# Routing turns in another order, unread activation splits dropped, waits for the last store moved, and weight preparation behind the first statistics

### What does this kernel compute?

```python
x = x + 0.5 * ffn(layernorm(x))
x = x + attn(layernorm(x))
x = x + 0.5 * ffn(layernorm(x))

def ffn(x):                                  # E = 15 experts, TOPK = 3, F = 256, FS = 512
    scores = softmax(x @ gate_w.T)
    topk_w, topk_idx = top_k(scores, 3)      # weights normalised to 1, comb is their (T, E) table
    h = einsum('td,efd->etf', x, fc1_w) + fc1_b
    xh, g = h[..., :F], h[..., F:]
    a = gelu(g) * xh * geglu_mult
    y = einsum('etd,te->td', einsum('etf,edf->etd', a, fc2_w) + fc2_b, comb)
    hs = x @ s_fc1_w.T + s_fc1_b             # the shared expert, for every row
    ys = (gelu(hs[..., FS:]) * hs[..., :FS] * s_geglu_mult) @ s_fc2_w.T + s_fc2_b
    return y + ys

def attn(x):                                 # in front of the recurrence: token shift, five mixes
    low = tanh((x + delta * mu_x) @ W_x1)    # delta = previous row - this row
    r, k, v, w, g = projections of x + delta * (low @ W_x2 + x_bias)
    S = exp(w_t) * S + k_t v_t ; o_t = r_t S + bonus      # step by step over the 4096 rows
    return (groupnorm(o) * gn_w + gn_b) * silu(g) @ W_o
```

### What does the change do?

Four things are changed. In the turns of `route`, ScalarE's `x_high` and VectorE's `x_low` for the next chunk, and VectorE's routing step of the turn, now stand ahead of the split of activation piece 0. In the first turn of `experts` the splits `a_high` and `a_low` of blocks 0 to 7 are left out. The wait for the landing of the last stores of `route` moves from the end of its ScalarE list into `experts`, ahead of GpSimd's first indirect DMA and VectorE's first `w2_low`. In the attention, the centring of the weights of v moves behind VectorE's first reciprocal, and the scaled head sums behind GpSimd's first offset.

```diff
+WHOLE = U - 2
@@ phase_experts
-                route(tag, x_src, w1, w2, sums)
-                experts(tag, w1, w2, sums)
+                s_out = route(tag, x_src, w1, w2, sums)
+                experts(tag, w1, w2, sums, s_out)
@@ route, vector: turn
-                            if f:
+                            if f > 1:
                                 a_low(c, f - 1)
-                            elif c:
+                            elif f == 0 and c:
                                 a_low(c - 1, KFS - 1)
                             if f < len(between):
                                 between[f]()
-                            if f == 1 and c + 1 < NC:
-                                x_low(c + 1)
+                            if f == 1:
+                                if c + 1 < NC:
+                                    x_low(c + 1)
+                                a_low(c, 0)
@@ route, scalar: turn
+                            if f == 1 and c + 1 < NC:
+                                x_high(c + 1)
                             if f:
                                 a_high(c, f - 1)
                             elif c:
                                 a_high(c - 1, KFS - 1)
-                            if f == 1 and c + 1 < NC:
-                                x_high(c + 1)
@@ route, scalar: end
                     store(NC - 1)
-                    act.wait_ge(s_out, 16 * NC)
@@ experts, gpsimd
+                        if b == 0:
+                            pool.wait_ge(s_out, 16 * NC)
@@ experts, scalar: gelu and turn
-                        after(act, s_alo, b - 1)
+                        after(act, s_alo, b - 1 - WHOLE)
...
-                            if not first or q >= 1:
+                            if not first or q >= U - 1:
                                 a_high(*at(h, q, -1))
@@ experts, vector: a_low, w2_low and turn
-                        dve.wait_ge(s_ahi, b + 1)
+                        dve.wait_ge(s_ahi, b + 1 - WHOLE)
...
                     def w2_low(e):
+                        if e == 0:
+                            dve.wait_ge(s_out, 16 * NC)
...
-                            if not first or q >= 1:
+                            if not first or q >= U - 1:
                                 a_low(*at(h, q, -1))
@@ experts, tensor: fc2
-                        pe.wait_ge(s_alo, b + 1)
+                        pe.wait_ge(s_alo, b + 1 - WHOLE)
@@ attention, gpsimd: from x_sum to offset
+                    def offset(n):
+                        pool.wait_ge(S["rs"], n + 1)
+                        after(pool, S["y"], n)
+                        pool.tensor_tensor(nb[:, :], nm[:, :], rs[:, :], ALU.mult).then_inc(S["nb"], 1)
                         if n == 0:
                             pool.wait_ge(S["w"], 16 * 16)
                             pool.tensor_scalar(uhead[:, :], headsum[:, HS:HS + P], uk[:, 0:1], None,
                                                ALU.mult).then_inc(S["cst"], 1)
@@ attention, vector
+                    def centre_wv():
+                        dve.wait_ge(S["w"], 16 * 16)
+                        wv_h = wv[:, :, :].rearrange("p k (h v) -> p (k h) v", v=DV)
+                        ch.link(dve.tensor_reduce(wvm[:, :], wv_h, AX, ALU.add))
+                        ch.link(dve.tensor_scalar(wvm[:, :], wvm[:, :], 1.0 / DV, None, ALU.mult))
+                        dve.tensor_tensor(wv_h, wv_h, bcast(wvm[:, :], 2, DV), ALU.subtract).then_inc(S["pre"], 1)
+
                     def scale(n):
                         dve.wait_ge(S["sd"], n + 1)
                         after(dve, S["y"], n)
                         dve.reciprocal(rs[:, :], sd[:, :]).then_inc(S["rs"], 1)
+                        if n == 0:
+                            centre_wv()
@@ attention, vector: ahead of the loop over body (the same five lines)
-                    dve.wait_ge(S["w"], 16 * 16)
...
```

More of the change, by code:

```diff
@@ L829, in _, with experts @@
                     fc2(NC - 1)
-        def experts(tag, w1, w2, sums):
+            return s_out
+        def experts(tag, w1, w2, sums, s_out):
             def s(n):
@@ L1278, in x_sum @@
                                                ALU.mult).then_inc(S["cst"], 1)
[L1280 to L1283, removed]
                     def mixed(n, i, k):
```

### What did one profiled run look like?

The page is one execution under the profiler, slowest core; times in us unless marked ns, Lnnn a source line. Parts: engine busy times, 40 slices in busy tenths (PEclk is TensorE's granted clock), DMA queues, the critical chain, the costliest instruction groups (busy, mean ns, idle before and its releaser), DMA issues. The chain is left out here.

```text
span 1558.5 us, 31658 instructions
## 1 busy us (share of the span) xinstructions
PE 1348.6 (87%) x9010; PEld 1088.2 (70%) x9011; DVE 1028.5 (66%) x2564; ACT 911.0 (58%) x2020; POOL 898.7 (58%) x744
## 2 busy tenths in 40 slices
PE   4988959999999558999999997469898799999991
PEld 3777858999999523454454554247777699999991
DVE  6646528666666436899899989276663576666661
ACT  6523348888888435555555545174333788888880
POOL 3477605555555535687788877226773255555553
PEclk9999979999999868899999999689999899999996
DMA  9545735666566530002211100236455456655556
GB/s 287 170 164 208 269 108 89 99 100 101 97 101 101 97 101 26 29 14 69 68 55 40 43 28 27 70 121 204 162 172 206 124 95 103 98 98 99 93 93 118
DMA packets 143880, 169.35 MB, mean 109 GB/s; under 512 B 21831, under 2 KB 128334, under 8 KB 142702
## 3 DMA queue, kind: packets, MB, share of 16 engines
q0 software_dynamic: 41808, 61.42, 22.3%
q1 hardware_dynamic: 93534, 98.44, 20.5%
q10 hardware_dynamic: 8448, 8.39, 1.5%
HBM read 92.28 MB, written 85.06 MB: 114 GB/s over the span
## 5 line engine op out<-in xcount | busy, mean ns | idle before, releaser
L1046 PE MATMUL m_eph<-m_exT,m_ew1s 128*128 128x128 f32 x3520 | 433.6, 277 | 2.2 <-ACT m_ew1s L914 1.4
L1046 PEld LDWEIGHTS m_eph<-m_exT,m_ew1s 128*128 128x128 f32 x3520 | 413.7, 193 | 5.4 <-issue 3.3
L895 POOL DMA_INDIRECT sum_scratch<-m_ey,m_esidx x110 | 173.5, 1577 | 173.1 <-DVE m_esidx L973 103.6
L373 POOL DMA_INDIRECT xg_scratch<-m_xg,m_pos x192 | 197.1, 1027 | 96.0 <-issue 77.0
L914 ACT ACTIVATE m_ew1s<-m_w 128x1028 f32 x220 | 233.8, 1063 | 20.1 <-issue 10.6
L981 DVE SCALAR_TENSOR_TENSOR m_eaT<-m_eph,m_ew1s,m_eaT 128x128 f32<-128x128 f32 x440 | 134.0, 346 | 126.5 <-ACT m_eaT L932 125.2
L775 PE MATMUL m_ph<-m_xTs,m_ws1s 128*128 128x512 f32 x768 | 188.0, 402 | 20.1 <-DVE m_aT L564 20.1
L1067 PE MATMUL m_epy<-m_ew2s,m_eaTs 128*128 x1224 | 195.6, 295 | 2.4 <-DVE m_ey L1003 1.3
L932 ACT ACTIVATE m_eaT<-m_eph,m_ew1s 128x128 f32<-128x128 f32 x440 | 137.8, 366 | 93.6 <-PE m_eph L1046 91.8
L1314 POOL TENSOR_TENSOR t_P<-t_S,t_rT 128x512 f32<-128x512 f32 x128 | 161.5, 1279 | 45.7 <-DVE t_S L1414 41.3
L775 PEld LDWEIGHTS m_ph<-m_xTs,m_ws1s 128*128 128x128 f32 x768 | 146.5, 194 | 55.1 <-DVE m_xTs L552 22.9
(11 more groups left out here) (218 smaller groups left out, 2188.7 us busy)
## 6 DMA issues: line engine op xcount, KB each, us to landing
m_exg<-xg_scratch SPq DMA_DIRECT2D x220, 136.0 KB, 2.3
m_w<-in_fc_wT SPq DMA_DIRECT2D x30, 512.0 KB, 6.2
t_part<-sum_scratch SPq DMA_DIRECT2D x16, 512.0 KB, 5.6
m_w<-in_fc_wT SPq DMA_DIRECT2D x30, 256.0 KB, 6.8
m_xg<-in_x SPq DMA_DIRECT2D x8, 512.0 KB, 7.4
sum_scratch<-m_xr ACTq DMA_DIRECT2D x8, 512.0 KB, 5.0
x_scratch<-t_x SPq DMA_DIRECT2D x8, 512.0 KB, 3.0
t_xr<-x_scratch SPq DMA_DIRECT2D x8, 512.0 KB, 3.9
```

Source lines behind the costliest of these rows:

```text
L373: pool.indirect_dma_start(out=xg_dram[:, :], out_offset=bass.IndirectOffsetOnAxis(ap=idx, axis=0), in_=rows, in_offset=None).then_inc(s_sc ...
L895: pool.indirect_dma_start(out=sums[b % 2][:, :], out_offset=bass.IndirectOffsetOnAxis(ap=sidx[b % R][:, 0:1], axis=0), in_=y[b % R][:, :], ...
L1046: last = pe.matmul(ph[q % 2][:, f, :], w1s[q % R][:, k * 2 * F + f * P:k * 2 * F + (f + 1) * P], xT[q % 2][:, k, :], start=k == 0, stop=k ...
```

### What were the times without the change?

| | |
|---|---|
| median of 3 runs | 1559.88 us (1554.69 to 1560.06) |
| the profiled execution, its own time | 1560.24 us |
| its span | 1558.5 us |
| mean granted TensorE clock | 0.936 |
| PE (TensorE) busy | 1348.6 us, 87% |
| DVE (VectorE) busy | 1028.5 us, 66% |
| ACT (ScalarE) busy | 911.0 us, 58% |
| POOL (GpSimd) busy | 898.7 us, 58% |

### What was expected?

TensorE was taken to set the pace where the first three parts act, and a serial chain at the attention's start; 14 + 5 + 4 + 4.8 = 27.8 us off 1559.9 gives 1532 us, range 1523 to 1545.

### What happened to the run time?

The edit saved 2.5% of the run time.

The kernel after took 1518.73 us (median of 4 runs, 1515.89 to 1525.46) against 1559.39 us before: a ratio of 0.9752, 95% interval 0.9711 to 0.9792. It is 40.7 us faster, where 27.8 us were forecast. In a later measurement the same two kernels, after and before, gave 1523.20 and 1557.86 us, a ratio of 0.9787 (0.9768 to 0.9806) and 34.7 us.

A forecast was written before the change was run, and what follows sets the result against it.

The forecast's parts named there:

- The routing turns: Turns of both routings: x work and routing step fill a 5.39 us hole, removing 14 of TensorE's 15.9 us waits.
- strongest way to a slower kernel: Experts' long stretches: granted clock falls from 1.00 to 0.93, kernel near 1572 us; slower by over 0.5% given 0.01.
- The borders: End of each routing: ScalarE idles 4.42 us, mostly for the last store's landing; 2.5 us saved twice, 5 us.
- row scatters that would end the shorter routing: Routing: row scatters or expert weight loads, not TensorE, end it; half of 14 us left, 1539 us; no separate chance.
- The first expert turn: First turn of experts: unread copies and residuals go, saving TensorE's 0.27 us wait over about seven blocks, two passes: 4 us.
- The attention: Attention's start: statistics began 5.1 us after x1 was ready, behind weight preparation; 4.8 us of it come through.

The follow-up runs named there:

- a third with the same code there: Kernel after with the attention's preparation of the v weights and head sums put back ahead of the first statistics: 1526.60 us, against 1523.20 us for the kernel after.
- A second kernel with the same turns: Kernel after with the old order of ScalarE and VectorE put back in the routing turns: 1549.85 us, against 1559.73 us for the kernel before.

### Why was the prediction right on the direction and too small?

The forecast was 27.8 us less, 1532 us; the kernel took 1518.7 us, 40.7 us less (34.7 us less when measured again). The main cause of the measured gain is the order in the routing turns: with that order alone the kernel took 1532.8 us against 1559.7 us, 27.0 us of the 35 to 41 that the whole change brought. In it and in the kernel after, TensorE's pauses ahead of the shared expert's first products went from 20.1 to 0.8 us, and these products from 188.0 to 179.1 us busy.

**The routing turns, forecast 14 us, measured 27 us.** The mechanism was right: ScalarE's copy of activation piece 0 waits for the second product of the chunk before, the split of the next x and the routing step had stood behind it, and put ahead of it they fit into the time that the engines had waited. What TensorE waits for last is VectorE's product of the next activation piece, one place further behind in the same list. With the x splits moved alone, and the routing step left behind, 9.9 us of pauses remained and the kernel took 1537.8 us, so both halves of the order count. This term, 14 us, was mis-sized, and is the step that failed, in two ways.

- The pauses were summed over windows from 95 and 1085 us on, 15.9 us, of which 14 were taken. The first long one, 3.46 us at 81 us of the span, lay outside. Over all turns it was 20.1 us, and all but 0.8 us of it went: 5.3 us more than was taken.
- The pauses were priced at their own length. Behind four of the nine pauses of over 1 us the granted clock was down, and 24 products took 7.3 instead of 5.7 us; means of 0.83 over 10 us became 1.00. Those four are 6.4 of the 8.9 us by which the products became cheaper. The other 2.5 us are the nine fresh starts: 48 products that run on take 11.07 us, and cut in two by a pause 5.63 and 5.72, 0.28 us more in sum. The forecast spoke of the clock only as a danger in the other direction, that a busier TensorE would be granted less; in the routing it was granted more. Fourteen unused small products put into the pauses of the kernel before took three of the four slow stretches away with no engine's order changed, which shows that the pause is their cause. The fourth stayed, with 1.95 us of its 3.46 us of pause left. The time with these fillers, 1556.5 against 1559.7 us, was not clear of noise. The Trainium skill, in "TensorE: Matmul & The Clock Gate", section "HAM oscillation — how this bites in real kernels", describes such a loop, where a wait in every round throttles TensorE and the next products start slow. The trace agrees in kind, with 7.3 against 5.7 us, but here only behind four of nine waits and not in every round.

The forecast's strongest way to a slower kernel, that the experts' long stretches would be granted less than 1.00, did not come: they read 1.00 after as before (285 to 485 us, 1240 to 1480 us).

**The borders, forecast 5 us, measured 2.0.** At the second border the load of the experts' rows came 0.86 us behind the last store instead of 3.40, the 2.5 us of the forecast. At the first it came 3.91 us behind it in both profiles of after, and 5.9 us in a third with the same code there. The forecast had named row scatters that would end the shorter routing, as a rival for the turns; they did not hold the turns up, but they took the border's gain. The last scatter started 0.2 us behind the last store, where it had started 21.5 us ahead. With the old order put back into the kernel after, the same border took 0.86 us, so that the forecast's 5 us came out where the turns stayed long.

**The first expert turn, forecast 4 us, measured about 2.** The two expert passes became 1.2 and 1.0 us shorter. The forecast took away in every block the 0.27 us that TensorE's weight load had stood idle. The row names no engine for it, but the load at 244.85 us comes 0.07 us behind ScalarE's copy of the block's x (244.32 us, 0.46 long), which points to ScalarE all the same. With the splits gone that idle time went in every second block only and is still 0.29 us in the others. ScalarE's activation now waits in this turn for TensorE's product of two blocks before, up to 0.6 us. From the first such product to the eighth, seven blocks, it was 21.89 us before and 21.07 after, 0.12 us a block.

**The attention, forecast 4.8 us, measured 3 to 4.** TensorE's first turn came 4.4 us earlier after the first load, held up last by the centred weights, as the forecast had it. The whole kernel lost 3.4 us when the preparation was put back, with ranges that overlap, and 2.0 us of such a loss stood at the first border of its profile. The stage itself read 458.5 to 462.2 us in three profiles with the new place and 460.6 to 466.3 us in five with the old, so the gain is about as large as the spread.

The three smaller parts together took 9.9 us off when the old order was kept, where 13.8 us were forecast. They were too high by 4 us, and the turns too low by 13, which is why the sum of 27.8 us came out low; the two errors have opposite signs, and without the first the sum would have missed by more.

### What carries over to other kernels?

A pause of the matmul engine that comes back in every turn of a loop may cost more than its length: look at the duration of the first products behind it, and add what they lose against the same products where the engine ran on. Sum such waits over the whole stage, not over the windows that happen to be at hand. Where an engine works through its list in order, what is ready and what waits should be compared entry by entry, since work behind a wait can be ahead of it for nothing; and when the end of a stage comes 17 us earlier, ask what else ends there, since a moved wait pays only where it was the last.

### What did the runs show of the hardware?

- Pauses of TensorE of 2.0 to 3.5 us were enough for the granted clock to fall behind them, but not each time: behind 2.00, 2.35, 2.38 and 3.46 us the next 24 products took 7.3 us, behind 1.98, 2.38, 2.41 and (with the x splits moved alone) 2.53 us 5.7 us. Behind 1.95 us at turn 2, with 1.68 us of unused products right ahead of it, they took 7.35 us. Behind pauses of 0.4 to 1.25 us none was slow. A second kernel with the same turns had its slow stretches behind the same four pauses.
- The pause of 2.95 us ahead of the last turn's second product, which no run removed, was followed by 12 products of 128x256 in up to 2.9 us in the kernel after, where 1.67 us is the usual time. In a third profile with the same code in this routing the clock stayed up behind the same pause, and the 12 products took 1.68 us. So one and the same pause is followed by the lower clock in one execution and not in another.
- The same kernel spread over 10.6 us (1515.89 to 1526.54 us, eight runs) with mean granted clocks of 0.939 to 0.946; the kernel before over 7.9 us.
- The row scatters of a routing mostly start 1.27 us apart (0.97 us and a gap of 0.30) and did not come faster when the turns did: one took 1027 ns in the mean before and 1079 ns after. With shorter turns they end the first routing: the last one starts at 192.81 us of the span, against 188.51 before.
